# Cross-attention with its row maxima in two row halves of TensorE and one multiply moved to GpSimd

## The chip, the cores and the metric

One core of a Trainium2 chip. The metric is the device time of one execution, in microseconds (us). The core has five engines that run side by side and meet only at semaphores: TensorE (PE, with its weight loads listed as PEld), VectorE (DVE), ScalarE (ACT), GpSimd (POOL) and SyncE (SP), which here only issues DMAs.

## The reference

A decoder layer, post-norm, on `x` of shape (4, 512, 512): self-attention, cross-attention to a context of 1024 rows, and a feed-forward part with ternary weights. The change lies in the cross-attention:

```python
Q = (query @ Wq).reshape(b, q_len, G, Hpg, dh) / sqrt(dh)   # b=4, q_len=512, G=4, Hpg=4, dh=32
K = (key @ Wk).reshape(b, kv_len, G, dh)                    # kv_len=1024
V = (value @ Wv).reshape(b, kv_len, G, dh)
scores = einsum('bqghd,bkgd->bghqk', Q, K) + m * rel        # rel = key index - query index, m a slope per head
scores = where(mask, scores, neg)
w = softmax(scores)
out = einsum('bghqk,bkgd->bqghd', w, V).reshape(b, q_len, 512) @ Wo
x = layernorm(x + out)
```

## The kernel before

The cross-attention (`cross_attention`, from L502) works through 16 groups `i`, one for each pair of batch `b = i // 4` and key head `g = i % 4`; a group has 4 query heads. Each group is a period of 32 slots. In slot `s` TensorE makes the scores of 128 keys (`kt = s // 4`) against the 512 queries of one head (`scores`, L853), transposed, so that keys lie on partitions; ScalarE takes their exponential (`exps`, L741); every fourth slot TensorE multiplies the last four by the values (`values`, L862). GpSimd adds the exponentials up over the key tiles two heads at a time (L706, 12 adds a period), and TensorE sums them over partitions with a matrix of ones (job `den`, slots 6 and 7 of the next period), the output of which DVE inverts in three pieces (`invert`, slots 8, 11 and 14) and multiplies into the context (`normalise`, slot 14).

The scores are fp32-accurate although the matmul runs in float32r, since queries and keys are split in a high and a low part: 128 rows hold `q_hi*k_hi`, `q_hi*k_lo`, `q_lo*k_hi` (32 rows each), and 32 more for the slopes, the mask and the row maximum (`TOP_ROW`), which is subtracted within the matmul. That row maximum is found one period ahead: for each of 16 units `m` (4 heads by 4 tiles of 128 queries) TensorE makes the scores of 128 queries against all 1024 keys, as two matmuls of 101 rows by 512 columns into two banks (`maxima`, L842), and DVE reduces the 1024 columns to one maximum (`maxima`, L926). Two such pairs of banks are used in turn, so that unit `m` waits until DVE has taken unit `m - 2`. Units go to slots 0, 1, 3, 4, 6, 7, ..., 21, 22 (`mx_slot`). In slot 26 the job `ext` transposes the maxima, and in slot 28 ScalarE sends them by two DMAs to the two rows of `q` (`send_top`), for which the next period's first scores wait.

All other work on TensorE is cut in pieces and placed in slots by hand (`cross_period`): projections `Q` of group `i + 2`, `K`, `V` and transposes `T` of the next batch, output projections `out` of the last batch. SyncE moves the parts of keys and queries to their rows by DMAs within SBUF (`stack_keys`: 4 DMAs, `stack_queries`: 12), strictly in the order of the program; the first maxima of a group wait for them (`stack_in`). In each first period of a batch it also loads the next context, `ctxT`, after the queries of `i + 2`. The order on every engine is that of the program, and a waiting instruction holds up all behind it.

## Time and profile before

| | |
|---|---|
| median of 3 runs | 1464.57 us (1458.22 to 1469.81) |
| profiled execution | 1455.63 us, span 1453.8 us |
| TensorE matmuls busy | 1211.6 us (83%) |
| VectorE busy | 914.5 us (63%) |
| GpSimd busy | 679.1 us (47%) |
| ScalarE busy | 624.3 us (43%) |
| mean granted TensorE clock | 0.935 of full speed |

The periods of the cross-attention run from 370 to 1034 us of the span. Busy time says how long an engine had an instruction in hand, not that it moved at its best: the multiply of DVE is counted as busy while it waits for its operands. In a timeline a row is a run of like instructions: its start, its length from the first start to the last end, and in brackets the idle time ahead of it with what ended it. Ends of matmuls are modelled, so the distance from one start to the next start is what counts for TensorE.

### The profile page before, as it was taken

How to read it: one execution, taken by the hardware profiler on the slowest of the kernel's cores; microseconds unless marked ns; L12 is line 12 of the kernel's file. 1: busy time of each engine (PE TensorE's matmuls, PEld its weight loads, DVE VectorE, ACT ScalarE, POOL GpSimd, SP SyncE). 2: the span in 40 equal slices, each digit the busy share in tenths (PEclk: the TensorE clock that was granted, in tenths of full speed). 3: DMA queues.
4: the chain of work that ended last, by engine and by line, in shares of the span. 5: the costliest groups of instructions: out<-in, count | busy, mean ns of one | idle time of the engine just before them, and what ended most of it. 6: DMA issues, size and time to landing. Idle time of an engine off the chain costs nothing. (4 is left out here: it accounts for less than half of the span.)

```text
span 1453.8 us, 15064 instructions
## 1 busy us (share of the span) xinstructions
PE 1211.6 (83%) x5378; PEld 605.7 (42%) x5410; DVE 914.5 (63%) x1086; ACT 624.3 (43%) x1050; POOL 679.1 (47%) x367
## 2 busy tenths in 40 slices
PE   5988888577889988998988998988547888888884
PEld 2434333234434443444434454433113455545553
DVE  0857596945666656667666676675136677767762
ACT  0243141410545544454544645446312565556544
POOL 1010011100667656865647756568602565556552
PEclk9999998878899999999999999999868999999997
DMA  8464253323111103002020110000031000000000
GB/s 319 156 259 145 81 172 130 115 70 100 58 40 35 41 21 91 23 22 56 16 77 23 35 44 22 12 23 1 1 125 53 8 8 16 15 15 8 16 15 23
DMA packets 43736, 90.53 MB, mean 62 GB/s; under 512 B 6328, under 2 KB 22588, under 8 KB 43088
## 3 DMA queue, kind: packets, MB, share of 16 engines
q1 hardware_dynamic: 33904, 53.88, 12.8%
q0 software_dynamic: 6048, 32.25, 6.1%
q10 hardware_dynamic: 3712, 3.48, 0.7%
q8 instruction: 42, 0.69, 0.2%
q14 instruction: 30, 0.25, 0.1%
HBM read 59.15 MB, written 12.47 MB: 49 GB/s over the span
## 5 line engine op out<-in xcount | busy, mean ns | idle before, releaser
L754 ACT ACTIVATE c_probs<-c_ps_s 128x512 f32<-128x512 f32 x512 | 294.9, 599 | 278.9 <-PE c_ps_s L860 267.3
L928 DVE TENSOR_REDUCE c_mx<-c_ps_mx 128x1 f32<-128x1024 f32 x256 | 306.2, 1215 | 167.0 <-PE c_ps_mx L849 165.4
L706 POOL TENSOR_TENSOR c_acc<-c_acc,c_probs 128x1024 f32<-128x1024 f32 x160 | 377.8, 2394 | 58.4 <-ACT c_probs L754 57.8
L860 PE MATMUL c_ps_s<-c_q,c_k 128*128 128x512 f32 x512 | 274.7, 561 | 23.8 <-ACT c_probs L754 16.4
L849 PE MATMUL c_ps_mx<-c_k,c_q 101*128 101x512 f32 x512 | 175.2, 425 | 43.8 <-DVE c_mx L928 34.4
L278 PE MATMUL a_ps_qkv<-a_w_qkv,a_xT 128*128 128x512 f32 x384 | 176.7, 621 | 16.3 <-DMA a_xT<-in_xT_t 8.3
L860 PEld LDWEIGHTS c_ps_s<-c_q,c_k 128*128 128x128 f32 x512 | 96.3, 194 | 195.4 <-ACT c_probs L754 132.4
L706 POOL TENSOR_TENSOR c_acc<-c_probs 128x1024 f32<-128x1024 f32 x32 | 75.4, 2379 | 208.6 <-PE c_ps_job L827 150.1
L873 PE MATMUL c_ps_pv<-c_probs,c_v 128*32 128x512 f32 x1024 | 138.0, 611 | 1.8 <-ACT c_probs L754 1.8
L849 PEld LDWEIGHTS c_ps_mx<-c_k,c_q 101*128 101x128 f32 x512 | 100.8, 202 | 86.1 <-DVE c_mx L928 45.5
L278 PEld LDWEIGHTS a_ps_qkv<-a_w_qkv,a_xT 128*128 128x128 f32 x384 | 76.5, 201 | 112.6 <-issue 94.6
L1367 DVE TENSOR_TENSOR f_h<-f_ps_u,f_act_g 128x512 f32<-128x512 f32 x64 | 44.3, 692 | 73.0 <-PE f_ps_u L1265 46.3
L935 DVE RECIPROCAL c_rden<-c_rden 128x171 f32<-128x171 f32 (+1 forms) x48 | 57.9, 1213 | 45.4 <-ACT c_rden L726 45.4
L1265 PE MATMUL f_ps_u<-f_w_up,f_xqT 128*128 128x512 bf16 x255 | 67.8, 388 | 21.5 <-DVE f_h L1367 17.2
L1257 PE MATMUL f_ps_g<-f_w_gate,f_xqT 128*128 128x512 bf16 x241 | 65.2, 392 | 19.3 <-ACT f_act_g L1163 11.2
L186 POOL DMA_DIRECT2D w_quantized<-a_w_ints x16 | 9.9, 621 | 151.5 <-DVE a_w_ints L416 150.4
L1171 ACT COPY f_hT<-f_ps_job 128x512 f32<-128x512 f32 x64 | 37.5, 587 | 82.5 <-PE f_ps_job L1275 82.5
L344 DVE TENSOR_TENSOR a_qkv<-a_ps_qkv,a_b_qkv 128x512 f32<-128x512 f32 x48 | 31.1, 686 | 66.3 <-PE a_ps_qkv L278 36.3
L1126 POOL TENSOR_TENSOR f_mix_b<-f_h 128x1024 f32<-128x1024 f32 x16 | 37.5, 2346 | 73.3 <-DVE f_h L1380 73.3
L169 POOL DMA_DIRECT2D a_w_raw<-in_w_ffn x32 | 19.9, 622 | 110.3 <-ACT a_w_raw L226 95.6
L300 PE MATMUL a_ps_o<-a_w_out,a_cxT 128*128 128x512 f32 x128 | 61.7, 640 | 11.3 <-DVE a_y L380 11.3
L1135 POOL TENSOR_TENSOR f_var<-f_moments,f_eps 128x1 f32<-128x1 f32 x16 | 15.5, 968 | 117.4 <-DVE f_moments L1405 117.4
(155 smaller groups left out, 1768.9 us busy)
## 6 DMA issues: line engine op xcount, KB each, us to landing
a_w_raw<-in_w_ffn POOLq DMA_DIRECT2D x32, 768.0 KB, 6.3
ctxT<-in_ctxT SPq DMA_DIRECT2D x4, 2048.0 KB, 9.6
c_q<-c_q_hi SPq DMA_DIRECT2D x128, 64.0 KB
w_quantized<-a_w_ints POOLq DMA_DIRECT2D x18, 384.0 KB, 2.8
c_k<-c_k_hi SPq DMA_DIRECT2D x32, 128.0 KB
c_q<-c_q_lo SPq DMA_DIRECT2D x64, 64.0 KB
out<-f_res SPq DMA_DIRECT2D x16, 256.0 KB, 2.0
a_w_qkv<-in_w_qkv SPq DMA_DIRECT2D x3, 1024.0 KB, 11.6
```

The lines of the kernel that those rows point to most:

```text
L278: last = nc.tensor.matmul(slot(i, n), xT[:, k, b, :], w_qkv[:, k, w * D:(w + 1) * D], start=k == 0, stop=k == KT - 1)
L300: last = nc.tensor.matmul(ps_o[b % 2][:], cxT[:, b, k, :], w_out[:, k, :], start=k == 0, stop=k == KT - 1)
L706: nc.gpsimd.tensor_tensor(to, old, pair_tile(n), ALU.add).then_inc(summed, 1)
L754: nc.scalar.activation(exp_tile(n), ps_s[n % 2][:], ACT.Exp).then_inc(exp_done, 1)
L849: n = nc.tensor.matmul(ps_mx[m % 2][:, c * S:(c + 1) * S], q[0:MX_ROWS, g, j, t * P:(t + 1) * P], k[0:MX_ROWS, g, c * S:(c + 1) * S], star ...
L860: nc.tensor.matmul(ps_s[n % 2][:], k[:, g, kt * P:(kt + 1) * P], q[:, g, j, :], start=True, stop=True).then_inc(s_done, 1)
L873: n = nc.tensor.matmul(ps_pv[DH * j:DH * j + DH, :], v[:, b % 2, kt, DH * g:DH * g + DH], exp_tile(HPG * cell + j), start=kt == 0, stop=kt ...
L928: nc.vector.tensor_reduce(out=mx[:, i % 2, m:m + 1], in_=ps_mx[m % 2][:], axis=AX.X, op=ALU.max).then_inc(mx_taken, 1)
L935: nc.vector.reciprocal(rden[:, cut], rden[:, cut]).then_inc(inverted, 1)
L1257: i = nc.tensor.matmul(ps_g[:], xqT[:, p, k * P:(k + 1) * P], w_gate[:, k, c * D:(c + 1) * D], start=k == 0, stop=k == KT - 1)
L1265: i = nc.tensor.matmul(ps_u[:], xqT[:, p, k * P:(k + 1) * P], w_up[:, k, c * D:(c + 1) * D], start=k == 0, stop=k == KT - 1)
L1367: nc.vector.tensor_tensor(h[:, p, c * D:(c + 1) * D], ps_u[:], act_g[:, c % 2, :], ALU.mult).then_inc(h_ready, 1)
```

## The change

Maxima now use only `q_hi*k_hi` and five rows of slopes and mask: 37 rows. The same queries stand at rows 0 to 36 and again at 64 to 100; the first half of the keys is read from `k` at row 0, the second half from a new tile `k_upper` at row 64. So the two matmuls of a unit lie in two different row halves of the array. The rows of the score matmul are laid out anew (108 rows instead of 128), and so need more DMAs: 7 for the keys of a group, 16 for its queries, and 18 instead of 5 for the constant rows at the start. Units go in pairs to slots 0, 3, 6, ..., 21. The multiply `normalise` goes from DVE (slot 14) to GpSimd, behind the adds of key tile 3. The tile `y` is gone: the residual sum is written to `x_sb` in place.

```diff
-MX_ROWS = 101
-TOP_ROW = 126
-EXT_ROW = 96
-MASK_ROW = 100
+EXTRA = 5
+MASK_EXTRA = 4
+EXT_ROW = 32
+LOW_ROW, LOW_ROWS = 39, 25
+TOP_ROW = 37
+UPPER = 64
+UPPER_EXT = 96
+REST_ROW = 101
+MX_ROWS = EXT_ROW + EXTRA
+ROWS = REST_ROW + DH - LOW_ROWS
...
 def mx_slot(v):
-    return 3 * v // 2
+    return v // 2 * 3
...
+        k_upper = sb("k_upper", [P, G, S], F32R)
...
-        STACK_IN = 16 * (3 * HPG + 3 + 1)
+        STACK_IN = 16 * (4 * HPG + 5 + 2)
...
-            sp.dma_start(q[EXT_ROW:P].rearrange("p g j s -> p (g j s)").bitcast(F32), staged["q_ext"]).then_inc(ext_in, 16)
+            for row in (EXT_ROW, UPPER_EXT):
+                sp.dma_start(q[row:row + EXTRA].rearrange("p g j s -> p (g j s)").bitcast(F32), staged["q_ext"]).then_inc(ext_in, 16)
             for g in range(G):
-                sp.dma_start(k[EXT_ROW:P, g, :].bitcast(F32), staged["k_ext"]).then_inc(ext_in, 16)
+                sp.dma_start(k[EXT_ROW:EXT_ROW + MASK_EXTRA, g, :].bitcast(F32), staged["k_ext"][0:MASK_EXTRA]).then_inc(ext_in, 16)
+                sp.dma_start(k[TOP_ROW:TOP_ROW + 2, g, :].bitcast(F32), staged["k_ext"][2:4]).then_inc(ext_in, 16)
+                sp.dma_start(k[UPPER_EXT:UPPER_EXT + EXTRA, g, :].bitcast(F32), staged["k_ext"][4:4 + EXTRA]).then_inc(ext_in, 16)
+                sp.dma_start(k_upper[UPPER_EXT:UPPER_EXT + MASK_EXTRA, g, :].bitcast(F32), staged["k_ext"][0:MASK_EXTRA, S:S2]
+                             ).then_inc(ext_in, 16)
...
-                for r, part in enumerate((k_hi, k_lo, k_hi)):
-                    sp.dma_start(k[DH * r:DH * r + DH, g, :].bitcast(F32), part[rows, :].bitcast(F32)
+                for row, part, start, end in ((0, k_hi, first, last), (LOW_ROW, k_hi, first, split), (UPPER, k_lo, first, last),
+                                              (REST_ROW, k_hi, split, last)):
+                    sp.dma_start(k[row:row + end - start, g, :].bitcast(F32), part[start:end, :].bitcast(F32)
                                  ).then_inc(stack_in[g], 16)
...
+            def normalise(i):
+                pool.wait_ge(inverted, 3 * (i + 1))
+                pool.wait_ge(pv_taken, i + 1)
+                nc.gpsimd.tensor_tensor(context(i), context(i), rden[:], ALU.mult).then_inc(normalised, 1)
...
+                    if kt == 3 and i:
+                        normalise(i - 1)
...
+            normalise(GROUPS - 1)
             spread(B - 1)
...
-                for c in range(2):
-                    n = nc.tensor.matmul(ps_mx[m % 2][:, c * S:(c + 1) * S], q[0:MX_ROWS, g, j, t * P:(t + 1) * P],
-                                         k[0:MX_ROWS, g, c * S:(c + 1) * S], start=True, stop=True)
-                n.then_inc(mx_done, 1)
+                for c, (row, keys) in enumerate(((0, k[0:MX_ROWS, g, 0:S]), (UPPER, k_upper[UPPER:UPPER + MX_ROWS, g, :]))):
+                    nc.tensor.matmul(ps_mx[m % 2][:, c * S:(c + 1) * S], q[row:row + MX_ROWS, g, j, t * P:(t + 1) * P],
+                                     keys, start=True, stop=True).then_inc(mx_done, 1)
...
-                nc.tensor.matmul(ps_s[n % 2][:], k[:, g, kt * P:(kt + 1) * P], q[:, g, j, :], start=True, stop=True).then_inc(s_done, 1)
+                nc.tensor.matmul(ps_s[n % 2][:], k[0:ROWS, g, kt * P:(kt + 1) * P], q[0:ROWS, g, j, :], start=True,
+                                 stop=True).then_inc(s_done, 1)
...
-                dve.wait_ge(mx_done, UNITS * i + m + 1)
+                dve.wait_ge(mx_done, 2 * (UNITS * i + m + 1))
...
-                    if i and s == 14:
-                        normalise(i - 1)
```

## Rows read from the trace of the kernel before

**Rows 1.** Waits of PE, 370 to 1072 us: total, times, longest

```profile
PE c_ps_mx L849 <- DVE c_mx L928: 32.9, 10, 5.4
...
PE c_ps_s L860 <- DMA c_q<-c_top: 7.2, 2, 4.0
```

**Rows 2.** Busy time in two periods: PE, PEld, DVE, ACT, POOL, clock, DMA

```profile
443.40:484.80 41.40, 40.61 (x187) 19.08 (x187) 25.48 (x24) 22.72 (x43) 32.59 (x14) 1.00 0.15 34
529.60:573.60 44.00, 37.74 (x163) 17.05 (x163) 31.03 (x25) 19.99 (x37) 28.18 (x13) 0.92 0.25 76
```

**Rows 3.** Tile c_cT, the multiply: ns min/median/max

```profile
L940 DVE TENSOR_TENSOR c_cT<-c_cT,c_rden x16: 691/3386/6043, 427.6 to 1050.7; 128x512 f32<-128x512 f32 x16
```

**Rows 4.** Timeline, 548 to 562 us

```profile
546.78 9.37 POOL L706 TENSOR_TENSOR c_acc<-c_acc,c_probs 128x1024 f32<-128x1024 f32 x4
...
550.67 6.03 DVE L940 TENSOR_TENSOR c_cT<-c_cT,c_rden 128x512 f32<-128x512 f32 x1
...
557.88 1.22 PE L849 MATMUL c_ps_mx<-c_k,c_q 101*128 101x512 f32 x2 [5.43 <-DVE c_mx L928]
```

**Rows 5.** Busy time in stretches behind such waits, columns as in Rows 2

```profile
555.00:561.70 6.70, 3.82 (x9) 2.73 (x9) 6.41 (x5) 1.45 (x3) 2.61 (x2) 0.50 0.77 253
...
957.70:961.10 3.40, 3.40 (x8) 1.94 (x6) 2.87 (x3) 2.10 (x4) 1.56 (x1) 0.50 0.06 16
```

**Rows 6.** Timeline of GpSimd, first adds of group 4

```profile
539.80 4.70 POOL L706 TENSOR_TENSOR c_acc<-c_probs 128x1024 f32<-128x1024 f32 x2 [10.07 <-PE c_ps_job L827]
```

**Rows 7.** Timeline of PE, first piece of `out` in group 4

```profile
562.91 1.13 PE L835 MATMUL c_ps_job<-c_wo,c_cT 128*128 128x512 f32 x2
```

**Rows 8.** Timeline of GpSimd, the last group

```profile
1019.22 23.64 POOL L706 TENSOR_TENSOR c_acc<-c_acc,c_probs 128x1024 f32<-128x1024 f32 x10
```

**Rows 9.** Timeline of PE, 604 to 607 us: maxima, values, a job

```profile
604.51 0.62 PE L849 MATMUL c_ps_mx<-c_k,c_q 101*128 101x512 f32 x2
605.07 1.06 PE L873 MATMUL c_ps_pv<-c_probs,c_v 128*32 128x512 f32 x8
606.07 1.13 PE L835 MATMUL c_ps_job<-c_wo,c_cT 128*128 128x512 f32 x2
606.63 0.80 PE L860 MATMUL c_ps_s<-c_q,c_k 128*128 128x512 f32 x1
```

**Rows 10.** Timeline of PE, 329 us, then 485 us

```profile
329.20 3.60 PE L803 MATMUL c_ps_job<-c_xT,wq 128*128 128x512 f32 x8
332.63 0.59 PE L803 MATMUL c_ps_pv<-c_xT,wq 128*128 128x512 f32 x1
...
485.09 0.62 PE L849 MATMUL c_ps_mx<-c_k,c_q 101*128 101x512 f32 x2
485.56 0.39 PE L860 MATMUL c_ps_s<-c_q,c_k 128*128 128x512 f32 x1
```

**Rows 11.** Timeline, start: last query DMAs of group 0, first maxima

```profile
339.16 2.49 SPq L648 DMA_DIRECT2D c_q<-c_q_lo  x4
...
343.09 1.22 PE L849 MATMUL c_ps_mx<-c_k,c_q 101*128 101x512 f32 x2 [9.44 <-DMA c_q<-c_q_lo]
```

**Rows 12.** Timeline, 439 to 444 us: last DMAs and first maxima of group 3

```profile
439.30 2.63 SPq L648 DMA_DIRECT2D c_q<-c_q_lo  x4
...
443.72 0.65 PE L849 MATMUL c_ps_mx<-c_k,c_q 101*128 101x512 f32 x2
```

**Rows 13.** Timeline, 482 us: last DMA of the keys of group 4

```profile
482.20 0.43 SPq L641 DMA_DIRECT2D c_k<-mask_rows  x1
```

**Rows 14.** DMA issues, 390 to 412 us: KB, us to landing

```profile
ctxT<-in_ctxT SPq DMA_DIRECT2D x1, 2048.0 KB, 9.9
...
c_q<-c_top ACTq DMA_DIRECT2D x2, 8.0 KB, 5.9
```

**Rows 15.** Timeline of SP, 556 us; tile c_top, 550 to 580 us

```profile
555.93 0.59 SPq L666 DMA_DIRECT2D ctxT<-in_ctxT  x1
...
L739 ACTq DMA_DIRECT2D c_q<-c_top x2: 526/566/607, 570.7 to 571.2; - x2
```

More of the change, by code:

```diff
@@ L631, in _ @@
             sp.wait_ge(mask_stored, 16)
-            sp.wait_ge(ext_in, 16 * (G + 1))
+            sp.wait_ge(ext_in, 16 * (4 * G + 2))
             def stack_keys(i):
@@ L636, in stack_keys @@
                 finished(sp, ("K", b, 1))
-                rows = slice(DH * g, DH * g + DH)
-                for r, part in enumerate((k_hi, k_lo, k_hi)):
-                    sp.dma_start(k[DH * r:DH * r + DH, g, :].bitcast(F32), part[rows, :].bitcast(F32)
+                first, split, last = DH * g, DH * g + LOW_ROWS, DH * g + DH
+                for row, part, start, end in ((0, k_hi, first, last), (LOW_ROW, k_hi, first, split), (UPPER, k_lo, first, last),
+                                              (REST_ROW, k_hi, split, last)):
+                    sp.dma_start(k[row:row + end - start, g, :].bitcast(F32), part[start:end, :].bitcast(F32)
                                  ).then_inc(stack_in[g], 16)
-                sp.dma_start(k[MASK_ROW:MASK_ROW + 1, g, :].bitcast(F32), mask_rows[b:b + 1, :]).then_inc(stack_in[g], 16)
+                sp.dma_start(k_upper[UPPER:UPPER + DH, g, :].bitcast(F32), k_hi[first:last, S:S2].bitcast(F32)
+                             ).then_inc(stack_in[g], 16)
+                row = EXT_ROW + MASK_EXTRA
+                sp.dma_start(k[row:row + 1, g, :].bitcast(F32), mask_rows[b:b + 1, :]).then_inc(stack_in[g], 16)
+                row = UPPER_EXT + MASK_EXTRA
+                sp.dma_start(k_upper[row:row + 1, g, :].bitcast(F32), mask_rows[b:b + 1, S:S2]).then_inc(stack_in[g], 16)
             def stack_queries(i):
@@ L645, in stack_queries @@
                 finished(sp, ("Q", i))
-                for r, part in enumerate((q_hi, q_hi, q_lo)):
-                    for j in range(HPG):
-                        sp.dma_start(q[DH * r:DH * r + DH, g, j, :].bitcast(F32),
-                                     part[DH * j:DH * j + DH, i % 2, :].bitcast(F32)).then_inc(stack_in[g], 16)
+                for j in range(HPG):
+                    first, split, last = DH * j, DH * j + LOW_ROWS, DH * j + DH
+                    for row, part, start, end in ((0, q_hi, first, last), (LOW_ROW, q_lo, first, split),
+                                                  (UPPER, q_hi, first, last), (REST_ROW, q_lo, split, last)):
+                        sp.dma_start(q[row:row + end - start, g, j, :].bitcast(F32),
+                                     part[start:end, i % 2, :].bitcast(F32)).then_inc(stack_in[g], 16)
             stack_keys(0)
@@ L935, in invert @@
                 nc.vector.reciprocal(rden[:, cut], rden[:, cut]).then_inc(inverted, 1)
-            def normalise(i):
-                dve.wait_ge(inverted, 3 * (i + 1))
-                dve.wait_ge(pv_taken, i + 1)
-                nc.vector.tensor_tensor(context(i), context(i), rden[:], ALU.mult).then_inc(normalised, 1)
             def residual(job):
@@ L944, in residual @@
                 dve.wait_ge(job_done, JOB[job] + 1)
-                if b and t == 0:
-                    dve.wait_ge(x_ready, NT * b)
-                nc.vector.tensor_tensor(y[:, t, :], bank(job), x_sb[:, t * B + b, :], ALU.add).then_inc(job_split, 1)
+                y = x_sb[:, t * B + b, :]
+                nc.vector.tensor_tensor(y, bank(job), y, ALU.add).then_inc(job_split, 1)
                 dve.wait_ge(job_split, SPLIT[job] + 1)
-                nc.vector.bn_stats(stats[:, t, :], y[:, t, :]).then_inc(stats_ready, 1)
+                nc.vector.bn_stats(stats[:, t, :], y).then_inc(stats_ready, 1)
                 dve.wait_ge(stats_ready, NT * b + t + 1)
@@ L979, in _ @@
                 invert(GROUPS - 1, piece)
-            normalise(GROUPS - 1)
             for t in range(NT):
@@ L1492 @@
     slopes = ((2.0 ** (-8.0 / H)) ** _np.arange(1, H + 1)).astype(_np.float32)
-    q_ext = _np.zeros((P - EXT_ROW, H, S), _np.float32)
-    k_ext = _np.zeros((P - EXT_ROW, S2), _np.float32)
+    q_ext = _np.zeros((EXTRA, H, S), _np.float32)
+    k_ext = _np.zeros((4 + EXTRA, S2), _np.float32)
     of_query = parts(-slopes[:, None] * _np.arange(S, dtype=_np.float32))
@@ L1498 @@
         q_ext[2 + n] = of_query[n]
-    q_ext[MASK_ROW - EXT_ROW] = 1.0
+    q_ext[MASK_EXTRA] = 1.0
     k_ext[0:2] = _np.arange(S2)
     k_ext[2:4] = 1.0
-    k_ext[TOP_ROW - EXT_ROW:] = 1.0
     had = _np.ones((1, 1), _np.float32)
@@ L1513 @@
         "wq": g["L0_xattn_Wq"], "wk": g["L0_xattn_Wk"], "wv": g["L0_xattn_Wv"], "wo": g["L0_xattn_Wo"],
-        "ident_b": _np.eye(P, dtype=bf16), "q_ext": q_ext.reshape(P - EXT_ROW, H * S), "k_ext": k_ext,
+        "ident_b": _np.eye(P, dtype=bf16), "q_ext": q_ext.reshape(EXTRA, H * S), "k_ext": k_ext,
     })
```

3 lines of the change are left out of this document (1 added, 2 removed).

## The prediction, written before the changed kernel was run

> **What bounds the kernel now.** I began with the slices of the page: in the cross-attention TensorE is busy almost throughout, and no other engine comes near it. The table of waits then says what interrupts it [rows 1]: 32.9 us in ten waits of the maxima for DVE's reduction, and 7.2 us in two waits for the DMA of the maxima. Cutting the stage in its periods shows two kinds [rows 2]: one of 41.4 us with TensorE full at full clock, and one of 44.0 us with only 37.7 us of matmuls, at a clock of 0.92. So the stage is bound by TensorE's queue, plus what holds that queue up.
>
> What holds it up is the multiply `normalise`. It has 512 columns, takes 0.69 us where nothing is beside it, and up to 6.04 us [rows 3]. The timeline shows why [rows 4]: it starts at 550.67 while GpSimd's adds run back to back until 556.15, and it ends at 556.70, right behind them. Reductions stand behind it on DVE, maxima behind those on TensorE, and TensorE sits idle for 5.43 us. Eight of the 16 multiplies take 5.4 to 6.0 us; the idle times are 3.0 us five times, 5.4 us three times, and 1.25 us once in group 14 (the tenth is a sliver). Behind seven of these the granted clock is 0.50 for 3.4 or 6.8 us [rows 5] (two of the seven stand there).
>
> **The change, step by step.**
>
> *The multiply goes to GpSimd.* On DVE nothing is left that reads two operands from SBUF within the periods, so all 32.9 us of waits go. The clock's falls go with them: TensorE's busy time within the seven stretches is 3.4, 3.8, 5.7, 5.7, 3.4, 3.5 and 3.4 us, 28.9 in all [rows 5] (the second and the last of them), at half speed, so half of it, 14.5 us, comes back. Check: group 3, 7 and 11 last 44.8, 43.8 and 44.8 us, and less their idle and half-clock shares 40.1, 40.8 and 40.2; groups 4, 8 and 12 give 36.7, 36.5 and 36.6. They agree with each other, so the subtraction is sound. Its lower bound is the waits alone (32.9), its upper one 47.4. I take 47.4.
>
> The multiply's price on GpSimd: an add of 1024 columns takes 2.35 us (two in 4.70) [rows 6], so half the columns take 1.2 us. The Trainium skill says the opposite of this edit: its page "GPSIMD Engine Reference", section "Engine selection", wants elementwise work on VectorE, GpSimd being some 2x slower with two inputs. By that rule the edit would cost half a microsecond per group; the rows show that in company the multiply costs DVE five times its own length, so the measurement goes against the rule here.
>
> Is it in the way there? It waits for the third reciprocal, which ended at 550.6 in group 4, while GpSimd's sixth add ended at about 539.8 + 6 x 2.34 = 553.8 [rows 6]: 3 us of cover, and 2.5 us or more in the other groups. Behind it the adds of key tiles 4 to 6 come 1.2 us later; ScalarE's exponentials need their buffers three key tiles later, which in periods of 36 to 43 us leaves room (GpSimd has 28 to 30 us of work in each). Its consumer `out` in slot 21 started at 562.91 in group 4 [rows 7]; less 5.43 and 1.9 us that is 555.6, and the product is ready at 553.8 + 1.2 = 555.0. So hardly a wait, 0.5 us in all. At the end there is no room: in group 15 the adds run without a break [rows 8], and the sum `den` waits for them. Two multiplies lie in that chain, 2.4 us, and the last is 1.2 us rather than 0.69: +3.0 us.
>
> *Maxima in row halves.* At full clock a float32r matmul of 512 columns goes by every 0.235 us (two in 0.47) [rows 10], so a pair of units, four matmuls, is 0.94 us of the queue. If two row halves run side by side, four matmuls take two such steps, 0.47 us. But the trace has a price for leaving the full array: the matmuls of `values` use 32 columns of it each. From the maxima's second start (604.51 + 0.23) to that block is 0.33 us instead of 0.23; the block takes 1.00 us, though two passes of a plain matmul take 0.86 (eight in 3.43) [rows 10]; and the first pass behind it takes 0.53 instead of 0.43, since the score matmul at 606.63 is entered some 0.03 behind the second pass [rows 9]. In all about 0.33 us in and out, all weight loads that can't be drawn ahead over the border. With 128 columns of weights instead of 32 the first load costs some 0.08 us more. So a pair costs 0.47 + 0.41 = 0.88 us. Saved: 0.06 us by 8 pairs, and 0.2 us, half a border, in each of the two slots (9 and 21) where `values` follows directly: 0.9 us per period, 13.5 us over the 15 periods that have maxima.
> The Trainium skill, "TensorEngine Tiling (Array Packing)", section "Key Properties", says that a change of tiling mode drains TensorE and that tiles then work in parallel. The first half agrees with rows 9 for column tiles; no row here shows row tiles, so the second half is only cited. Without the drain the saving would be the whole halving.
>
> Against that: the second unit of a pair now needs its banks one slot earlier, right after two reductions of 1.22 us; in stretches without jobs three slots are 3.2 us, so a late reciprocal makes it wait. I charge 0.37 us a period (bounds 0 and 1.2, one reciprocal), 5.5 us. The net of the maxima is -8 us. In the first 12 units, each alone between fill jobs, there is no pair to share the border: 0.235 + 0.41 = 0.64 instead of 0.47 us, +2 us.
>
> *More DMAs on SyncE's queue.* Each query DMA takes 0.62 us to issue (four in 2.49) [rows 11]; a group has 4 more of these (+2.5 us) and 3 more for keys (+1.7). Who waits:
> - The start. The first maxima begin 1.44 us after the last query DMA [rows 11], after a wait of 9.44 us. The four query DMAs add 2.5 us, the keys 0.7 more than their cover, and the 13 extra constant DMAs push the mask rows behind the load of `wo`, some 0.8 (bounds 0 and 4): +4.
> - Group 3, whose queries are late: the last DMA ends at 441.93, maxima start at 443.72 [rows 12]: 1.79 us, 1.44 of it landing. Left 0.35, needed 2.5: +2.2.
> - Groups 4, 8 and 12, whose keys come from slot 24: the last ends at 482.63 and maxima start at 485.09 [rows 10, 13]; left 1.0, needed 1.7: +0.7 each, +2.1. Groups 7, 11 and 15 keep half a microsecond.
> - The context load stands behind the queries. In group 0 its 2 MB take 9.9 us, and the maxima's DMA, sent meanwhile, lands only after 5.9 us [rows 14], for which TensorE waits 4.0 us [rows 1]. It starts 2.5 us later now: +2.4. In group 4 it was issued at 555.93 and the maxima sent at 570.7, clear of it [rows 15]. After: issued at 558.5, landed at 568, and the maxima sent at 570.7 - 7.3 - 0.7 = 562.7, right into it. I charge what group 0 pays, 3.5 us, for groups 4 and 8: +7, and +4 for a clock that falls behind such waits.
>
> *`y` gone:* nothing on the path; DVE only loses a wait for `x_ready` that was long met.
>
> **The sum.** -47.4 - 8 + 0.5 + 3 + 2 + 4 + 2.2 + 2.1 + 2.4 + 7 + 4 = -28.2 us, so 1455.6 becomes 1427.4 in the terms of the profiled execution. That lies 8.9 us under the median of the runs shown; on the median it is 1436 us.
>
> **Rivals.**
> *Serial halves, the slower side:* the two row halves don't overlap. Then a pair takes 4 x 0.235 + 0.41 = 1.35 instead of 0.94 us: +0.41 x 120 = +49 us, and 5 instead of 2 at the start; with the -8 lost that is 60 us on top of my number: 1496. It turns the sum from the point at which the second matmul of a unit starts more than 0.1 us after the first. For it: nothing in this trace runs in row halves. Against: the four column tiles of `values` do, eight passes of them in 1.06 us [rows 9]. This is also the case in which the change doesn't do what it says.
> *Free border:* row halves cost no border, pairs take 0.47 us. Saved 0.47 x 120 = 56 us instead of 8. GpSimd's chain (28.5 + 1.2 us of work, then `den`) holds periods above 33 us, and short ones run into it, so of the 48 us more some 35 arrive: 1401. Against: every block of `values` pays.
> *Waits eat it:* DVE's reductions, two in a burst, become the new hold-up at every pair after a reciprocal, 1.2 us by 15 periods, and the clock falls as it did: +18 us, 1454. For it: DVE is busy for 25 us of 41; against: that load falls by 3 us a period.
>
> **How the numbers follow.** My forecast 0.68, its own range 1420 to 1455; free border 0.14; waits 0.08; serial halves 0.10. The range for 8 in 10 leaves the serial case out and most of what is below 1403: 1403 to 1464. The border of 1% is 15 us, about what a measurement of this kernel can tell from no change: under 1450 lie the forecast nearly whole and the free border (0.76), within 1% the waits and the forecast's upper end (0.14), above it the serial halves (0.10).
>
> **What the profile after would show.** The multiply on GpSimd at 1.2 us, and no wait of the maxima for DVE over 2 us; a clock at 1.00 in groups 3, 9, 11, 13. The two matmuls of a unit a few ns apart, and a pair of units 0.8 to 0.9 us from its first start to the next block's. A wait for `c_top` of 3 to 6 us at the ends of groups 0, 4 and 8, and waits for `stack_in` of 1 to 2 us at groups 3, 4, 8, 12. I am wrong if halves start 0.2 us apart, if a pair takes 0.5 us, or if DVE's reductions still hold TensorE for tens of microseconds.

## The result and the profile after

| | median us | lowest to highest | runs |
|---|---|---|---|
| before | 1464.57 | 1456.53 to 1473.82 | 13 |
| after | 1454.86 | 1449.44 to 1457.68 | 13 |

The ratio is 0.9937, with a 95% interval of 0.9911 to 0.9962: 9.7 us less, or 0.6%. That is inside the 1% called no change here. The forecast was 28 us less, at 1436 us. The time lies within the range of 1403 to 1464, but the change is a third of the one forecast.

The profiled execution of the changed kernel took 1457.68 us, with a span of 1455.9, the longest of its 13. That of the kernel before, 1455.63 us, was shorter than all 13 in the table. So the two spans alone would say "slower"; what a kernel gains or loses as a whole is therefore given as a difference of medians, and the profiles are read for places.

The page of the changed kernel; the groups have their count, then busy time and mean ns, then the idle time ahead of them and what ended it:

```profile
PE 1215.7 (84%) x5410; PEld 552.1 (38%) x5410; DVE 853.2 (59%) x1070; ACT 622.7 (43%) x1050; POOL 694.4 (48%) x383
...
PEclk9999898876688999899999999999778999999997
...
L886 PE MATMUL c_ps_s<-c_q,c_k 108*128 108x512 f32 x512 | 278.3, 575 | 41.8 <-ACT c_probs L781 25.0
...
L876 PE MATMUL c_ps_mx<-c_k,c_q 37*128 37x512 f32 x256 | 105.4, 483 | 26.5 <-DMA c_q<-c_q_lo 23.3
```

The slices of the clock (PEclk) are lowest in the ninth to eleventh, 291 to 400 us, the start of the cross-attention. The waits of TensorE, from 370 to 1072 us as in [rows 1]:

```profile
PE c_ps_s L886 <- ACT c_probs L781: 25.0, 57, 1.4
PE c_ps_s L886 <- DMA c_q<-c_top: 16.8, 7, 5.0
...
PE c_ps_mx L876 <- DVE c_mx L955: 3.1, 7, 1.0
PE c_ps_mx L876 <- DMA c_q<-c_q_lo: 3.0, 2, 2.7
```

The 32.9 us of waits for DVE's reduction are down to 3.1, none over 1.0 us. The waits for `c_top`, the DMA of the maxima, are up from 7.2 to 16.8 us. The multiply, by its tile:

```profile
L712 POOL TENSOR_TENSOR c_cT<-c_cT,c_rden x16: 1261/1282/1312, 458.5 to 1052.5; 128x512 f32<-128x512 f32 x16
```

It takes 1.28 us each time, where [rows 3] had 0.69 to 6.04 on DVE. Next, TensorE's timeline at full clock, with a pair of units in it:

```profile
530.16 1.02 PE L830 MATMUL c_ps_job<-c_xT,wq 128*128 128x512 f32 x2
530.62 0.79 PE L886 MATMUL c_ps_s<-c_q,c_k 108*128 108x512 f32 x1
531.34 0.49 PE L876 MATMUL c_ps_mx<-c_k,c_q 37*128 37x512 f32 x1
531.34 0.49 PE L876 MATMUL c_ps_mx<-c_k_upper,c_q 37*128 37x512 f32 x1
531.67 0.39 PE L876 MATMUL c_ps_mx<-c_k,c_q 37*128 37x512 f32 x1
531.68 0.39 PE L876 MATMUL c_ps_mx<-c_k_upper,c_q 37*128 37x512 f32 x1
532.00 1.13 PE L830 MATMUL c_ps_job<-c_xT,wq 128*128 128x512 f32 x2
```

The halves of a unit start within 10 ns of each other, the two units 0.33 us apart, and the next block 0.32 to 0.33 us behind. So halves do overlap. The step from one unit to the next is longer than the 0.235 us of full-array matmuls, and the border is cheaper than forecast.

Now the stage cut in pieces, columns as in [rows 2]: the constants and the first stacking, the first maxima, groups 0 to 3, and the 16 groups but the last microseconds together.

```profile
319.10:355.50 36.40, 15.58 (x42) 8.15 (x42) 2.75 (x4) 4.13 (x7) 0.23 (x4) 0.69 0.43 81
355.50:386.90 31.40, 24.60 (x105) 13.46 (x105) 20.00 (x18) 3.32 (x5) 0.00 (x0) 0.72 0.21 54
386.90:428.50 41.60, 35.64 (x131) 12.69 (x131) 19.64 (x18) 18.68 (x34) 28.02 (x12) 0.79 0.24 75
428.50:469.80 41.30, 38.58 (x155) 12.65 (x155) 22.75 (x21) 19.32 (x36) 25.24 (x12) 0.81 0.09 22
469.80:515.80 46.00, 41.99 (x186) 16.33 (x186) 24.34 (x23) 22.97 (x43) 33.26 (x15) 0.93 0.12 32
515.80:555.80 40.00, 38.12 (x218) 18.33 (x219) 22.90 (x21) 20.73 (x39) 29.21 (x13) 1.00 0.17 45
...
387.00:1035.00 648.00, 603.96 (x2774) 232.41 (x2774) 364.81 (x356) 333.29 (x605) 461.65 (x215) 0.95 0.13 37
```

Group 3 lasts 40.0 us at full clock, and 44.8 before. Groups 0 and 1 run at 0.79 and 0.81 and last 41.6 and 41.3, where they lasted 36.1 and 36.9. Before the first score matmul the stage loses 10.8 us in its first piece (25.6 before) and 4.1 in its second (27.3 before). Group 3 shows what the change can do; the start shows where much of the gain is spent.

The clock also falls later on, at 580.5 us in group 4:

```profile
573.70:580.50 6.80, 6.35 (x34) 2.35 (x26) 6.62 (x7) 4.50 (x9) 6.80 (x4) 1.00 0.21 57
580.50:587.30 6.80, 6.80 (x18) 2.39 (x17) 2.46 (x3) 0.96 (x2) 6.80 (x4) 0.50 0.33 75
```

TensorE was busy for 6.35 of the 6.80 us ahead of that fall; no late DMA stands there. Experiment 5 has the same place without halves.

SyncE's queue at the start, first by its waits (total, times, longest), then by its issues:

```profile
SPq L611 <- DMA c_k_upper<-staged_k_ext: 10.0, 1, 10.0
SPq L651 <- DMA mask_rows<-c_acc: 2.1, 1, 2.1
```

```profile
342.93 0.52 SPq L667 DMA_DIRECT2D c_q<-c_q_hi  x1
343.50 0.74 SPq L667 DMA_DIRECT2D c_q<-c_q_lo  x1
...
353.44 0.74 SPq L667 DMA_DIRECT2D c_q<-c_q_lo  x1
...
355.53 0.79 PE L876 MATMUL c_ps_mx<-c_k,c_q 37*128 37x512 f32 x1 [20.24 <-DMA c_q<-c_q_lo]
```

SyncE waits 10.0 us for constants before it may stack anything. The query DMAs then come in pairs, 0.52 to 0.56 us for 32 rows and 0.72 to 0.77 for 25 or 7 rows, 16 of them in 11.3 us (342.93 to 354.19). In the kernel before, the 12 took 7.4 us. TensorE waits 20.24 us for the last, where [rows 11] had 9.44.

### The profile page after: what moved, and what is told of

It reads as the page before. It is cut to its first block and busy times, and to the rows that moved or that the text cites. A ratio compares the mean times of both kernels' runs of the same rounds, so it can differ in the third digit from the quotient of the medians.

```text
span 1455.9 us, 15218 instructions
## 1 busy us (share of the span) xinstructions
PE 1215.7 (84%) x5410; PEld 552.1 (38%) x5410; DVE 853.2 (59%) x1070; ACT 622.7 (43%) x1050; POOL 694.4 (48%) x383
## 5 line engine op out<-in xcount | busy, mean ns | idle before, releaser
L955 DVE TENSOR_REDUCE c_mx<-c_ps_mx 128x1 f32<-128x1024 f32 x256 | 299.7, 1212 | 191.4 <-PE c_ps_mx L876 190.8
L886 PE MATMUL c_ps_s<-c_q,c_k 108*128 108x512 f32 x512 | 278.3, 575 | 41.8 <-ACT c_probs L781 25.0
L886 PEld LDWEIGHTS c_ps_s<-c_q,c_k 108*128 108x128 f32 x512 | 94.7, 195 | 229.8 <-ACT c_probs L781 124.8
L900 PE MATMUL c_ps_pv<-c_probs,c_v 128*32 128x512 f32 x1024 | 146.8, 647 | 1.5 <-ACT c_probs L781 1.5
L876 PE MATMUL c_ps_mx<-c_k,c_q 37*128 37x512 f32 x256 | 105.4, 483 | 26.5 <-DMA c_q<-c_q_lo 23.3
L876 PE MATMUL c_ps_mx<-c_k_upper,c_q 37*128 37x512 f32 x256 | 105.4, 483 | 0.0
L1275 PE MATMUL f_ps_g<-f_w_gate,f_xqT 128*128 128x512 bf16 x256 | 68.5, 392 | 18.1 <-ACT f_act_g L1181 11.1
L876 PEld LDWEIGHTS c_ps_mx<-c_k,c_q 37*128 37x128 f32 x256 | 42.6, 198 | 82.1 <-issue 40.8
L1144 POOL TENSOR_TENSOR f_mix_b<-f_h 128x1024 f32<-128x1024 f32 x16 | 37.5, 2346 | 73.0 <-DVE f_h L1398 73.0
L300 PE MATMUL a_ps_o<-a_w_out,a_cxT 128*128 128x512 f32 x128 | 62.0, 643 | 11.3 <-DVE a_y L380 11.3
L1153 POOL TENSOR_TENSOR f_var<-f_moments,f_eps 128x1 f32<-128x1 f32 x16 | 15.5, 966 | 117.4 <-DVE f_moments L1423 117.4
```

The lines of the kernel that those rows point to most:

```text
L300: last = nc.tensor.matmul(ps_o[b % 2][:], cxT[:, b, k, :], w_out[:, k, :], start=k == 0, stop=k == KT - 1)
L876: nc.tensor.matmul(ps_mx[m % 2][:, c * S:(c + 1) * S], q[row:row + MX_ROWS, g, j, t * P:(t + 1) * P], keys, start=True, stop=True).then_in ...
L886: nc.tensor.matmul(ps_s[n % 2][:], k[0:ROWS, g, kt * P:(kt + 1) * P], q[0:ROWS, g, j, :], start=True, stop=True).then_inc(s_done, 1)
L900: n = nc.tensor.matmul(ps_pv[DH * j:DH * j + DH, :], v[:, b % 2, kt, DH * g:DH * g + DH], exp_tile(HPG * cell + j), start=kt == 0, stop=kt ...
L955: nc.vector.tensor_reduce(out=mx[:, i % 2, m:m + 1], in_=ps_mx[m % 2][:], axis=AX.X, op=ALU.max).then_inc(mx_taken, 1)
L1275: i = nc.tensor.matmul(ps_g[:], xqT[:, p, k * P:(k + 1) * P], w_gate[:, k, c * D:(c + 1) * D], start=k == 0, stop=k == KT - 1)
```

## The experiments

Groups are counted from first score matmul to first score matmul. "Low clock" is time at the lower of TensorE's two levels, a granted clock of 0.50. The expectations name kernels by labels: e1 is kernel 1 below, e2 is 2, e4 is 3, e5 is 4, e6 is 5, e7 is 6, e8 is 7, e9 and e16 are 8, e12 is 9, e10 and e11 are 10, and e13, e15 and e14 are the three versions of 11. "Theory A" and the rivals mean in each of them what it says of them.

**1. The multiply alone.** The kernel before, with the multiply on GpSimd.

```diff
 # DVE, slot 14 and the end
-                    if i and s == 14:
-                        normalise(i - 1)
 # GpSimd, behind the adds of key tile 3
+                    if kt == 3 and i:
+                        normalise(i - 1)
```

> The kernel before with one edit: the multiply moved to GpSimd. Theory A (the multiply's gain is as large as forecast, and the rest of the change gives it back): the waits of the maxima for DVE fall from 32.9 us to under 3, and the time falls by 28 to 42 us against the kernel before (47 less 3 at the end, and a few us where the context load now meets the DMA of the maxima). Rival B (the waits only turn into others, for ScalarE or GpSimd): under 15 us of gain, with waits of the scores for ScalarE or GpSimd grown by 20 us or more.

1416.56 us, ratio 0.9681 (0.9655 to 0.9707): 47.8 us less, above the 28 to 42 expected and a little more than the 43.9 that the forecast's terms for it give. Its waits of TensorE:

```profile
PE c_ps_s L868 <- ACT c_probs L762: 17.5, 45, 1.3
PE c_ps_s L868 <- DMA c_q<-c_top: 9.7, 5, 4.0
...
PE c_ps_mx L857 <- DVE c_mx L936: 0.2, 1, 0.2
```

The waits for the reduction are gone, and the low clock in the periods falls from 48 to 17 us. So the rest of the change costs 38.3 us on top of this kernel, where the forecast had 15.7. All that follows looks for those.

**2. The multiply back.** The changed kernel with the multiply on DVE, in slot 14 and at the end as before.

```diff
 # GpSimd
-                    if kt == 3 and i:
-                        normalise(i - 1)
 # DVE
+                    if i and s == 14:
+                        normalise(i - 1)
```

> The changed kernel with the multiply back on VectorE in slot 14, so only the row halves, the pairs, the new rows and their DMAs. Theory A: 20 to 35 us slower than the kernel before (16 us at the start, 10 to 15 in groups 0 to 2, and the eight long multiplies as before). Rival B (row halves and DMAs cost nothing): within 5 us of the kernel before.

1542.24 us, ratio 1.0549 (1.0498 to 1.0601). That is 78 us above the kernel before, where at most 35 were expected, and 87 us above the changed kernel, nearly twice what the multiply was worth in the kernel before. Kernel 6 comes back to it.

**3. The stacking DMAs alone.** Kernel 1 with the changed kernel's DMAs per group (7 for keys instead of 4, 16 for queries instead of 12), full-array maxima at the old slots, and no `y`.

```diff
-        STACK_IN = 16 * (3 * HPG + 3 + 1)
+        STACK_IN = 16 * (4 * HPG + 5 + 2)
...
+                    for row, part, start, end in ((0, q_hi, 0, 32), (64, q_lo, 0, 25), (32, q_hi, 0, 32), (89, q_lo, 25, 32)):
```

> The multiply on GpSimd, maxima on the full array as before, but keys and queries moved in as many DMAs as in the changed kernel (7 and 16 for a group, in pieces of 32, 25 and 7 rows), and no tile y; the constant rows in 5 DMAs as before. Theory A (the DMAs are the main cost): 10 to 20 us slower than the multiply alone, the first maxima 4 to 5 us later, a wait of 2 to 3 us before the maxima of group 3 and of about 1 us before those of groups 4, 8 and 12. Rival C (the row halves are the main cost): within 4 us of the multiply alone.

1442.11 us, ratio 0.985 (0.9825 to 0.9875): 25.5 us above kernel 1, where 10 to 20 were expected; the forecast's terms for it come to 20.9. Its first piece of the stage, and its waits:

```profile
317.90:347.60 29.70, 15.56 (x42) 8.13 (x42) 2.76 (x4) 4.14 (x7) 0.23 (x4) 0.73 0.54 133
```

```profile
PE c_ps_s L871 <- DMA c_q<-c_top: 20.2, 9, 5.5
```

The waits for the maxima's DMA rise from 9.7 to 20.2 us, the collision with the context load that the forecast named. The first piece grows by 4.1 us.

**4. The pairs alone.** Kernel 1 with `mx_slot` changed, full-array maxima.

```diff
-    return 3 * v // 2
+    return v // 2 * 3
```

> The multiply on GpSimd and the units in pairs at every third slot, maxima on the full array. If the pairs cost what I charged for the later reductions (0.37 us a period), it is 5 us slower than the multiply alone; if the order of the slots is free, within 2 us; if pairs are bad for the exponentials, waits of the scores for ScalarE grow by 5 us or more.

1421.0 us, ratio 0.9716 (0.9694 to 0.9738): 4.4 us above kernel 1. The forecast charged 5.5 us for late reductions on DVE. But TensorE's waits for those stay as they were (0.2 us), and its waits for ScalarE's `c_probs` grow from 17.5 to 27.1 us: the size was right, the path was another.

**5. Everything but the halves.** The changed kernel with full-array maxima of 101 rows: rows relabelled, the same DMAs, the same slots.

```diff
-((0, k[0:MX_ROWS, g, 0:S]), (UPPER, k_upper[UPPER:UPPER + MX_ROWS, g, :]))
+((0, k[0:MX_ROWS, g, 0:S]), (0, k[0:MX_ROWS, g, S:S2]))   # MX_ROWS = 101
```

> The changed kernel with one thing undone: maxima on the full array (101 rows) again, in the same pairs, with the same 18 constant and 23 stacking DMAs and the multiply on GpSimd. Theory A (the halves save what I forecast, 0.06 us a pair and the shared border, while the constants and DMAs cost the rest): 8 to 15 us slower than the changed kernel, with its low-clock time of about 71 us in the periods. Rival D (row halves make the clock stay low for longer after each wait): as fast as the changed kernel or faster, with 40 us or less of low clock in the periods, although each pair takes 0.94 us instead of 0.87.

1454.96 us over 10 runs, ratio 0.9954 (0.9929 to 0.9979), against 1454.86 and 0.9937 for the changed kernel: 0.1 us by the medians, 2.5 by the ratios, both within the intervals. The halves, the part that the change is named after, gain nothing in it that can be told from zero. Rival D had said so, with 40 us or less of low clock here; theory A had this kernel 8 to 15 us slower. Its windows: group 3, the place in group 4 shown above for the changed kernel, and the groups together.

```profile
502.40:543.70 41.30, 39.46 (x218) 21.85 (x219) 22.90 (x21) 20.81 (x39) 29.25 (x13) 1.00 0.17 43
561.60:568.40 6.80, 6.35 (x33) 3.05 (x33) 6.53 (x7) 4.62 (x9) 6.80 (x4) 1.00 0.17 47
568.40:575.20 6.80, 6.80 (x25) 2.99 (x25) 3.13 (x3) 2.68 (x5) 6.80 (x4) 1.00 0.28 72
...
380.00:1030.00 650.00, 602.67 (x2774) 281.22 (x2774) 364.89 (x356) 333.33 (x605) 462.20 (x215) 0.98 0.13 37
```

At full clock the halves save 1.3 us in group 3 (41.3 to 40.0) and 1.3 us of TensorE's busy time (39.46 to 38.12). Over all groups TensorE is busy for 604 us in either kernel: with halves at a mean clock of 0.95, without at 0.98. The low clock in the groups is 71 us with halves and 32 without. The saved work comes back as work done slowly.

This is not the accident of one execution: the mean granted clock is 0.917 to 0.928 in all 13 runs of the changed kernel, and 0.932 to 0.937 in all 10 of this one. Nor are longer low stretches all of it. At the same point of group 4, 17.9 us behind its first score matmul, TensorE was busy for 6.35 of 6.80 us in either kernel; with halves the clock then falls to 0.50, without them it stays at 1.00.

**6. The same with the multiply on DVE**, to see whether that repeats.

> As e6, with the multiply on VectorE in slot 14: e2 without the row halves. Theory A: the low clock of e2 (173 us in the periods, against 48 before) comes from the pairs and the DMAs, so this one is as slow as e2, 1530 to 1550 us, with over 120 us of low clock. Rival D: the halves are behind it, so 40 to 70 us faster than e2, with 50 to 80 us of low clock.

1540.16 us, ratio 1.0532 (1.048 to 1.0585), against 1542.24 with halves (kernel 2). Here theory A's forecast holds (1530 to 1550 us, over 120 us of low clock): the slowness of kernel 2 comes without the halves too. Again they gain nothing, and again the clock is lower with them. The groups of kernel 2, then of this one:

```profile
386.80:1116.00 729.20, 637.92 (x2774) 247.09 (x2774) 447.35 (x371) 333.34 (x606) 444.09 (x200) 0.88 0.12 33
```

```profile
383.00:1120.00 737.00, 643.55 (x2773) 295.46 (x2773) 454.70 (x371) 333.39 (x605) 443.78 (x200) 0.92 0.12 33
```

The low clock takes 173 us with halves and 123 without; the mean clock is 0.882 to 0.895 in the four runs with, and 0.908 to 0.914 in the four without. The multiply of this kernel, then what TensorE waited for:

```profile
L959 DVE TENSOR_TENSOR c_cT<-c_cT,c_rden x16: 693/5912/8458, 443.9 to 1138.3; 128x512 f32<-128x512 f32 x16
```

```profile
PE c_ps_mx L868 <- DVE c_mx L947: 50.3, 16, 7.9
```

The multiply's median is 5.9 us here and 3.4 in [rows 3]. In this company the one instruction per group is worth 85 us (1540.16 less 1454.96). Its waits and the clock behind them (123 us low against 32 in kernel 5) are where they go; why it takes longer here than in the kernel before was not taken apart.

**7. `wo` later.** The changed kernel with the load of `wo` behind the stacking of the first two groups. If the constants are late because they share the queues with `wo`, this gives them back.

```diff
-            sp.dma_start(wo[:], A["wo"]...).then_inc(wo_in, 16)   # ahead of the mask rows
+            sp.dma_start(wo[:], A["wo"]...).then_inc(wo_in, 16)   # behind stack_queries(1)
```

> The changed kernel with the 1 MB load of wo issued behind the stacking DMAs of the first two groups instead of ahead of the mask rows. If the constants' delay comes from sharing the DMA engines with wo, the first maxima come 5 to 8 us earlier (347 to 351 us) and the time falls by 5 to 15 us with the clock that goes with the wait; if it comes from the constants' own descriptors, under 3 us.

1452.43 us over 10 runs, ratio 0.994 (0.9905 to 0.9976). A miss: 2.4 us below the changed kernel by the medians and none by the ratios, so nothing that can be told from zero; 5 to 15 us were expected if `wo` was the cause. SyncE's wait for the constants falls from 10.0 to 8.4 us and that for the mask rows from 2.1 to 0.2; the first piece of the stage shrinks from 36.4 to 32.2 us, but the first maxima behind it take 32.4 instead of 31.4. So `wo` is a part of the late start and not all of it, and what it gives back there doesn't reach the total.

**8. The context load later, without the rest.** Kernel 1 with the load of `ctxT` behind the landing of the maxima in the second group of a batch.

```diff
-                if g == 0 and b + 1 < B:
+                    if g == 1 and b + 1 < B:
+                        sp.wait_ge(top_in, TOP_IN * (i + 1))
                         sp.wait_ge(job_done, JOB["V", b, 1] + 1)
                         sp.dma_start(ctxT[:], A["ctxT"][b + 1]...)
```

> The multiply on GpSimd alone, and the load of the next context issued only when the maxima of the next group have landed, behind the keys. Expected: the waits for c_top at the end of groups 0, 4 and 8 fall from 4.0 us and less to about 0.5 us, and the clock's fall behind the first goes: 3 to 9 us faster than the multiply alone (1408 to 1414 us). If the load is then late for the keys' projection, a new wait in the third group of a batch, and nothing gained.

1409.71 us, ratio 0.9653 (0.961 to 0.9697), 6.9 us below kernel 1 by the medians and 4.1 by the ratios: about what [rows 14] cost in kernel 1. The waits for `c_top` fall from 9.7 to 4.7 us, the low clock in the groups from 17 to 7. Repeated later it gave 1408.88 (0.9651, 0.9606 to 0.9696):

> The kernel of e9 once more, on the same chip as e15: 1408 to 1412 us. By both theories 3 to 6 us slower than e15 if the halves' 1 us a period, less the pairs' waits, is kept from group 2 on.

**9. The context load later in the changed kernel**, the same edit.

> The changed kernel with the context load behind the landing of the maxima, as in e9. The waits of 4.1, 2.4 and 5.0 us at the ends of groups 0, 4 and 8 go, and with them the falls of the clock behind them (17, 7 and 7 us): 15 to 25 us faster than the changed kernel, 1430 to 1440 us. If the low clock is the row halves' own doing and not the waits', only the waits of 10 us come back.

1432.35 us, ratio 0.9788 (0.9739 to 0.9838): 22.5 us below the changed kernel. Its wait for the maxima's DMA:

```profile
PE c_ps_s L886 <- DMA c_q<-c_top: 5.8, 5, 3.2
```

Only 11.0 of the 22.5 us are the waits themselves (16.8 less 5.8). The other half goes with the clock: 33 us low instead of 71, and work at half speed gives back up to half of those 38. In this kernel 11 us of waits cost twice their length; in kernel 1, 5.0 us of waits cost 6.9, some 1.4 times.

**10. Halves with few DMAs, and the same with the full array.** From kernel 8: pairs, no `y`, one more key DMA per group and 4 more constants, and 37-row maxima in halves at rows 0 and 64; against it the same kernel with 101 rows. The version with halves leaves the slope and the mask out of the maxima of the lower keys, and the renewal of the mask out of those of the upper.

```diff
+                sp.dma_start(k_upper[64:64 + DH, g, :].bitcast(F32), k_hi[rows, S:S2].bitcast(F32)).then_inc(stack_in[g], 16)
...
+                for c, (row, keys) in enumerate(((0, k[0:37, g, 0:S]), (64, k_upper[64:101, g, :]))):   # full array: (0, k[0:101, ...]) twice
```

> The row halves without the new layout: on top of e9 (multiply on GpSimd, context later) units in pairs, two matmuls of 37 rows in two row halves, with one more DMA per group (the high part of the upper keys) and 4 more constant ones. It leaves out of the maxima of the lower half of the keys the slope and the mask, and out of the upper half the renewal of the mask. If the halves are worth their 1 us a period at full clock (theory A), 10 to 18 us faster than e11 and about 5 to 10 faster than e9. If the halves make the clock fall more also where nothing waits (rival D), low clock over 40 us in the periods, and no faster than e11.

> The control of e10: the same DMAs, pairs and order, maxima in 101 rows on the full array, complete. About 4 us slower than e9 for the pairs, 0 to 5 us for the DMA: 1413 to 1419 us, with under 20 us of low clock in the periods.

Halves 1412.95 us (0.9654, 0.9607 to 0.9701), full array 1418.68 (0.9693, 0.9646 to 0.9741): 5.7 us for the halves where nothing else collides, where theory A had 10 to 18. And the version with halves is 3.2 us slower than kernel 8, which has neither them nor the pairs; it had been expected 5 to 10 faster. Halves first: the first maxima, group 0, group 3; then the full array: a low stretch at the start, group 0, group 3.

```profile
344.10:376.90 32.80, 25.64 (x105) 14.38 (x105) 20.09 (x18) 3.32 (x5) 0.00 (x0) 0.71 0.22 51
376.90:416.20 39.30, 36.43 (x131) 13.01 (x131) 19.63 (x18) 18.20 (x34) 25.73 (x12) 0.77 0.14 33
492.60:532.40 39.80, 37.97 (x218) 18.31 (x219) 22.89 (x21) 20.64 (x39) 29.20 (x13) 1.00 0.17 41
```

```profile
364.00:374.20 10.20, 5.16 (x11) 2.79 (x11) 4.65 (x6) 2.68 (x5) 0.00 (x0) 0.50 0.02 3
370.70:405.10 34.40, 31.54 (x130) 14.82 (x130) 19.70 (x18) 18.16 (x34) 25.80 (x12) 0.95 0.16 38
483.40:524.30 40.90, 39.14 (x218) 21.83 (x218) 22.89 (x21) 20.65 (x39) 29.22 (x13) 1.00 0.17 40
```

From group 1 to the last score matmul neither kernel leaves full clock, and there the halves save 14.2 us in the 14 periods that have maxima (560.6 against 546.4, first scores of group 1 to those of group 15): 1.0 us a period, where 0.9 was forecast. But the first maxima take 32.8 us rather than 27.3, and group 0 39.3 rather than 34.4: 10.4 us lost ahead of group 1. The low stretches there are 20.5 and 23.9 us long with halves, 10.2 and 10.2 without.

**11. Full array only in the first maxima, or also in group 0.** Kernel 10 with a condition on the group, and a third version that also goes back to single slots.

```diff
+                if i == 0:      # in the other version: if i <= 1
+                    halves = ((0, 101, k[0:101, g, 0:S]), (0, 101, k[0:101, g, S:S2]))
-    return v // 2 * 3           # third version, with i == 0
+    return 3 * v // 2
```

> As e10, but the first 16 units, which stand singly between the first jobs ahead of group 0, run on the full array. Both theories name the gain of e10 over e11 (1 us a period in groups 2 to 14) as real and its loss of 11 us up to the end of group 0 as the clock's. If the clock stays low there because of the row halves standing singly among the first jobs, the first scores come at 370 to 371 us as in e11, group 0 takes 34 us, and the kernel 1400 to 1406 us. If it is the halves within group 0 that keep the clock low, group 0 stays at 38 us or more and the kernel at 1407 us or more. The maxima leave out what e10 leaves out, except in the first group, which is complete.

> As e13, with the units one by one in slots 0, 1, 3, 4, ... as before the change. Each unit then pays the border alone: by the forecast's terms 0.64 us a unit against 0.44 in a pair, less what pairs lose in waits for ScalarE (4 us by e5): 15 to 35 us slower than e13.

> As e13, with the maxima made during group 0 on the full array too, so that row halves begin with group 1, when the clock is full. If halves are what holds a low clock low (rival D, now limited to times at which it is low already), the low clock at the start of group 0 lasts 10 us as in e11 instead of 24, group 0 takes 34.4 us instead of 38.5, and the kernel 1403 to 1407 us, the fastest so far. If the halves of group 0 are not the cause, group 0 stays at 38 us.

The maxima computed in a group's period are the next group's, so `i == 0` keeps the start alone on the full array, `i <= 1` group 0's period too. The first gives 1408.9 us (0.9632, 0.9601 to 0.9664), the second 1405.83 (0.9625, 0.9581 to 0.967), the one with single slots 1431.56 (0.9787, 0.9754 to 0.982). All three came as expected, the first by the branch in which the halves within group 0 keep the clock low. The first version's low stretch, its last 13.7 us alone, its groups 0 and 3, then the second's group 0:

```profile
366.30:390.20 23.90, 18.34 (x50) 6.54 (x49) 12.44 (x12) 7.20 (x12) 7.01 (x3) 0.50 0.02 4
376.50:390.20 13.70, 13.41 (x38) 4.61 (x38) 7.69 (x7) 4.43 (x8) 7.01 (x3) 0.50 0.01 1
373.20:411.70 38.50, 36.02 (x131) 12.82 (x131) 19.64 (x18) 18.21 (x34) 25.31 (x11) 0.78 0.14 34
...
488.00:527.80 39.80, 38.00 (x218) 18.33 (x219) 22.90 (x21) 20.66 (x39) 29.18 (x13) 1.00 0.18 41
```

```profile
371.50:405.70 34.20, 31.59 (x131) 14.86 (x131) 19.71 (x18) 18.27 (x34) 25.61 (x11) 0.95 0.16 38
```

This is the sharpest pair of rows in the study. The two kernels and kernel 10's full-array one do the same up to the first scores, and the clock falls in all of them at the same point (366.3 us here, 364.0 in the full-array one, whose stage began 2 us earlier). With full-array maxima in the period that follows it is back after 10.2 us, with halves after 23.9. TensorE's idle time, most of it the wait for the maxima's DMA, lies in the first 10.2 us, which the kernels share; in the 13.7 us that only the halves have, it was busy for 13.41. Kept out of group 0, the halves give the fastest kernel of all; beside it on the same chip kernel 8 took 1408.88 us, 3 us more. It leaves part of the maxima's terms out, as kernel 10 does, and its clock falls twice more, for 3.4 us in groups 12 and 14. Of the kernels that compute everything, kernel 8 is the fastest. Single slots cost 22.7 us: a border for every unit, which is what the pairs are for.

## Why the prediction was wrong

| part | forecast us | measured us | from |
|---|---|---|---|
| multiply on GpSimd | -43.9 | -47.8 | kernel 1 against before |
| stacking DMAs, with what they collide with | +20.9 | +25.5 | kernel 3 against 1 |
| constants at the start, and pairs | +6.3 | +12.8 | kernel 5 against 3 |
| row halves | -11.5 | -0.1 | after against kernel 5 |
| sum | -28.2 | -9.6 | |

The forecasts are the terms of the sum: -47.4 + 0.5 + 3; then 3.2 + 2.2 + 2.1 + 2.4 + 7 + 4; then 0.8 + 5.5; then -13.5 + 2. The measured ones are differences of medians. By the ratios, each to the runs of the kernel before beside it, they are -46.7, +24.8, +15.2 and -2.5 us, and the last can't be told from zero within some 5 us.

**The step that failed is "Maxima in row halves".** It makes 11.4 of the 18.6 us of error. The saving of TensorE's time was right: 0.9 us in a full-clock period forecast, 1.0 to 1.3 measured. A pair takes 0.66 us from its first start to the next block's, and about 0.1 us each for the step into it and for the first pass behind it: 0.86, where 0.88 was forecast. Only the split was off: the step from unit to unit is 0.33 us, not 0.235, and the border about 0.3 rather than 0.41.

What the sum lacked is the price of halves in clock, a term that it put at nothing. The forecast counted the clock only as something that falls behind waits, for as long as before, and gave the multiply credit for its end. With halves the low clock takes 71 us against 32 (after and kernel 5) and 173 against 123 (kernels 2 and 6). One place shows that a low stretch lasts longer with them, 23.9 us against 10.2 (kernels 11 and 10), and another that the clock falls with them where it doesn't without, at equal busy time (580.5 us, under kernel 5).

In the changed kernel this eats the whole saving. Against kernel 5, the first maxima are 3.8 us longer, group 0 1.4, group 1 3.2 and group 2 1.8, about what the later groups save (8.8 us together). The first maxima had a term of their own, +2 us for units that stand alone; kernels 5 and 10 measure 3.8 and 5.5, the longer low clock with it.

| kernel | up to first maxima | first maxima | low clock in the groups |
|---|---|---|---|
| before | 25.6 | 27.3 | 48 |
| 1, multiply alone | 25.6 | 27.3 | 17 |
| 3, with stacking DMAs | 29.7 | 28.4 | 29 |
| 5, all but halves | 35.0 | 27.5 | 32 |
| after | 36.4 | 31.4 | 71 |
| 9, context later | 35.4 | 30.3 | 33 |
| 10, halves | 26.5 | 32.8 | 18 |
| 10, full array | 25.8 | 27.3 | 4 |
| 11, halves after the start | 26.2 | 27.1 | 17 |
| 11, halves after group 0 | 25.9 | 27.2 | 10 |

The columns are us from the stage's first DMA to the first maxima, from there to the first score matmul, and of low clock from then to the last score matmul. Where halves run at the start the second column is 3 to 5.5 us longer. Where the third can be compared at equal work (after and 5; the rows of 10 and 11) halves make it longer.

**The start was mis-sized.** Forecast +4 up to the first maxima, measured +10.8 in the stage (25.6 to 36.4). About 4.1 come with the stacking DMAs (kernel 3), 5.3 more with the constants (kernel 5: 35.0), for which 0.8 was charged with a bound of 4. The last 1.4 lie between two kernels that do the same up to there, so that is how far one profile of the piece can be trusted. Two readings were too cheap: 16 query DMAs take 11.3 us and 12 took 7.4, 3.8 more and not 2.5, since those of 25 or 7 rows take 0.73 us to issue; and SyncE waits 10.0 us for the constants to land, of which the profile before could show nothing, as they weren't late there. Moving `wo` away (kernel 7) shortened the piece by 4.2 us, and the kernel by nothing that can be told from zero.

**Right in kind, and in the main for the reasons given:**
- The multiply. All of DVE's waits in [rows 1] went but 3.1 us; on GpSimd it takes 1.28 us, and nothing waits for it but 5.6 us at the end of the last group. The Trainium skill, "SBUF — State Buffer", section "SBUF: two separate sides", says that DVE and GpSimd share a pair of SBUF ports that one instruction holds to its end. The multiply's end right behind GpSimd's last add in [rows 4] fits that, and so does 1.28 us when no one on DVE asks for the pair. But one add is only 2.35 us: the 8.5 us at most of kernel 6 are as long as several in a row.
- The context collision. Waits of 4.1, 2.4 and 5.0 us stand ahead of the scores of groups 1, 5 and 9, where the kernel before had 4.0, 0.5 and 0.5: +0.1 for +2.4 forecast, then +1.9 and +4.5 for +3.5 each. The clock behind them, +4 in the sum, was 17.1, 6.8 and 6.8 us low. Kernel 9 got 22.5 us back, and 6.9 of those kernel 8 gets back from the collision that was there before; the other 15.6 stand against 13.4 forecast. So this term held in kind and nearly in size, with less of it in the waits and more in the clock.
- Queries of group 3 late: 2.7 us, forecast 2.2. Keys of groups 4, 8 and 12: 0.7 us each was forecast, and hardly any came: the first maxima start 0.48 to 0.51 us behind the first scores there, and 0.40 in groups 5, 9 and 13.
- Halves that overlap. The Trainium skill, "TensorEngine Tiling (Array Packing)", section "Key Properties", has tiles working in parallel, and the 10 ns between halves agree. The drain that it names for a change of mode doesn't stand out: the step out of a pair is 0.32 to 0.33 us, and the one within it, which changes no mode, is 0.33 too.

**Right in size by another path:** the pairs. They cost 4.4 us, forecast 5.5, but by way of ScalarE and not of DVE (kernel 4). That is luck.

**Rivals.** Serial halves are refuted by the 10 ns, the free border by the 40.0 us of group 3 (a free one would give 37.5, 41.3 less 8 times 0.47). "Waits eat it" named the time, 1454 us, but not the mechanism: DVE's reductions don't hold TensorE. Its other half, that the clock falls as it did, is what happened, in other places. Of what the profile should have shown, the clock of 1.00 holds in groups 3 and 13, while groups 9 and 11 have 6.5 and 3.4 us of low clock. Groups 0 and 1, which the forecast didn't name, have 17.7 and 15.5 us.

**Open.** No run shows why the clock is lower with halves. The rows show that it is, with as many matmuls, and with TensorE busy for 13.41 of 13.7 us in one place and 6.35 of 6.80 in another; they exclude that it is idle time, DMA traffic (the two kernels 10 have the same DMAs) or the multiply. Whether it is the 37 rows or the halves side by side was not tried: no kernel ran 37-row maxima one after the other. Nor is it settled how the 5.3 us of the constants divide between `wo`, their number and their shape: only `wo` was moved. In kernel 9, without the collision, the clock still falls for 3.4 us in group 4 and 6.8 in group 14, where no late DMA stands either.

## What to carry to other kernels

A change that packs TensorE's work tighter should be priced at both clock levels: take the stretches at low clock from the profile, and charge them longer, above all at the start, where TensorE comes out of a wait. Take a wait added to TensorE at more than its length (11.0 us of waits gone gave 22.5 in one kernel, 5.0 gave 6.9 in another), and look for what it meets (a 2 MB load, a landing, a semaphore that everything stands behind) rather than for its issue time. And run the parts alone before the whole: one moved instruction was worth 47.8 us, and all that came with it cost 38.3.
